# Products that nobody reads, between the token lists, ahead of the first scores and behind the first maxima, in an adaLN block with sparse attention and eight experts

## The diff under test

A helper `idle_products(count, width)` issues `count` bf16 products of a 128x128 weight with 128 x `width` columns (512 or 128) into a part of PSUM that holds nothing at the time. No engine waits for them and nothing reads what they write. They stand at five places of TensorE's program: five wide ones ahead of the first list, one wide one behind each of six lists, seven wide ones behind the lists, one narrow one behind each of the first 28 units, and four wide ones ahead of the first chunk. In all, 22 wide and 28 narrow products are added and nothing is removed.

```diff
+            def idle_products(count, width):
+
+                for _ in range(count):
+                    mm(ST[:, 1, 512:512 + P * width], identb[:, :],
+                       lowerb.rearrange("p (a c) -> p a c", a=1).to_broadcast([P, width, P]), start=True, stop=True)
+
             pe.wait_ge(kv_ready, NT // 2)
             pe.wait_ge(q_ready, 4 * PARTS)
+            idle_products(5, 4)
             for i in range(AHEAD):
                 index_mm(i)
                 row_to_partition(i)
+                idle_products(1, 4)
+            idle_products(7, 4)
...
             pe.wait_ge(qs_even, 96)
             for u in range(12):
                 score_unit(u)
+                idle_products(1, 1)
             pe.wait_ge(prepared0, 2)
...
             pe.wait_ge(kt_odd, 1)
             for u in range(12, LAST[0] + 5):
                 score_unit(u)
+                idle_products(1, 1)
             pe.wait_ge(q_ready, 4 * PARTS)
             turn_m(0)
             for u in range(LAST[0] + 5, LEAD):
                 score_unit(u)
+                idle_products(1, 1)
+            idle_products(4, 4)
```

## The computation

```python
h1 = relu(hidden_states @ r_w1.T + r_b1)
routing_scores = sigmoid(sigmoid(h1 @ r_w2.T + r_b2))
attn = einsum('bhqd,bhkd->bhqk', q, k) / sqrt(D)            # 16 heads, D = 8
_, top_idx = top_k(rs_t, k_keep)                             # 819 of 2048 tokens
sparse = where(keep[:, :, None, :], attn, NEG_INF)
out = einsum('bhqk,bhkd->bhqd', softmax(sparse), v)
...
expert_ids = argmax(softmax(x @ router_w.T))
output = sum over e of mask_e * (square(relu(x @ fc_e)) @ proj_e.T)
```

## The kernel as it stood

| what | value |
|---|---|
| median of 3 runs | 492.07 us (491.04 to 492.14) |
| the profiled execution | 491.75 us, span 489.9 us |
| granted clock of TensorE, mean | 0.884 |
| busy, share of the span | PE 84%, DVE 81%, ACT 65%, POOL 43% |

### One profiled run, no edit

One profiled execution on the slowest core, in us unless ns is written; L12 is line 12 of the kernel. 1 busy time (PEld: TensorE's weight loads), 2 busy tenths in 40 slices (PEclk: granted clock), 3 DMA queues, 4 the chain that ended last, 5 costly groups with the idle time before them and its releaser, 6 DMA issues.

```text
span 489.9 us, 11101 instructions
## 1 busy us (share of the span) xinstructions
PE 410.8 (84%) x4053; PEld 200.0 (41%) x4053; DVE 396.3 (81%) x1066; ACT 316.3 (65%) x488; POOL 213.0 (43%) x296
## 2 busy tenths in 40 slices
PE   3677485789999999999999999999999864199873
PEld 3342362223333334333433343333333244099862
DVE  8788977768999999999789969999999754646541
ACT  2425300158889888888678868888888942077652
POOL 3300087663433455358638624543004000377775
PEclk9888655559999999999999989999999975599998
DMA  8022610001121130120110010010000031022110
GB/s 262 1 96 77 174 26 7 8 24 26 27 79 25 29 79 27 59 48 25 50 36 2 8 37 4 7 38 3 3 2 3 24 97 55 21 73 62 60 32 17
DMA packets 20438, 21.22 MB, mean 43 GB/s; under 512 B 5964, under 2 KB 16016, under 8 KB 20384
## 3 DMA queue, kind: packets, MB, share of 16 engines
q1 hardware_dynamic: 14928, 16.12, 11.2%
q0 software_dynamic: 5168, 4.00, 3.8%
q10 hardware_dynamic: 288, 0.39, 0.3%
HBM read 14.41 MB, written 7.27 MB: 44 GB/s over the span
## 4 chain that ended last, share of the span: by engine, by line
PE 57%; DVE 20%; issue 7%; POOL 7%; ACT 4%; DMA 3%; POOLq 1%; DVEq 0%; ACTq 0%
PE OP L1534 18%; PE ST L1516 16%; DVE tile_max L1091 8%; POOL G L579 5%; PE ST L1666 3%; DMA KV<-rows_dram,owner 3%; PE SC L1655 3%; PE OP L1543 2%; DVE PR L961 2%; PE ST L1493 2%; PE SC L1471 1%; PE ST L1499 1%; PE SC L1469 1%; ACT PR L814 1%; ACT MT L781 1%
## 5 line engine op out<-in xcount | busy, mean ns | idle before, releaser
L1091 DVE TENSOR_REDUCE tile_max<-SC 128x1 f32<-128x410 f32 (+1 forms) x512 | 268.9, 577 | 27.5 <-PE SC L1469 23.9
L814 ACT ACTIVATE PR<-ST 128x1024 f32<-128x1024 f32 (+1 forms) x224 | 214.8, 961 | 29.3 <-PE ST L1516 26.6
L579 POOL DMA_INDIRECT G<-kv_dram,idx x104 | 107.9, 1038 | 133.0 <-ACT PR L814 68.9
L1534 PE MATMUL OP<-PR,VS 128*32 128x256 f32 x1536 | 124.3, 397 | 2.8 <-POOL VS L628 1.6
L1516 PE MATMUL ST<-QS,KT 51*128 51x512 bf16 (+1 forms) x416 | 121.9, 393 | 2.2 <-DMA QS<-MT 1.5
L1469 PE MATMUL SC<-KT,QS 48*128 48x410 bf16 x256 | 81.0, 359 | 2.2 <-ACT KT L774 1.0
L1516 PEld LDWEIGHTS ST<-QS,KT 51*128 51x128 bf16 (+1 forms) x416 | 29.7, 95 | 91.3 <-issue 62.9
L1534 PEld LDWEIGHTS OP<-PR,VS 128*32 128x32 f32 x1536 | 35.9, 110 | 36.7 <-ACT PR L814 23.7
L703 POOL DMA_INDIRECT KV<-rows_dram,owner x23 | 24.6, 1068 | 50.9 <-DVE owner L1297 44.2
L1471 PE MATMUL SC<-KT,QS 48*128 48x409 bf16 x128 | 45.6, 356 | 0.5 <-DVE tile_max L1091 0.3
L1473 PE MATMUL SC<-KT,QS 48*128 48x358 bf16 x128 | 43.2, 338 | 0.6 <-DVE tile_max L1091 0.5
(11 more groups left out here) (262 smaller groups left out, 536.7 us busy)
## 6 DMA issues: line engine op xcount, KB each, us to landing
kv_dram<-KV SPq DMA_DIRECT2D x4, 512.0 KB, 2.9
WE<-in_w_fc SPq DMA_DIRECT2D x8, 256.0 KB
WE<-in_w_proj SPq DMA_DIRECT2D x8, 256.0 KB
G<-kv_dram,idx POOLq DMA_INDIRECT x104, 2.3
q_parts_dram<-QP SPq DMA_DIRECT2D x3, 512.0 KB, 3.7
QS<-q_parts_dram SPq DMA_DIRECT2D x16, 96.0 KB
X<-in_x SPq DMA_DIRECT2D x4, 256.0 KB, 5.9
QS<-q_parts_dram SPq DMA_DIRECT2D x16, 64.0 KB
```

Of the source, the lines that this page charges most:

```text
L579: pool.indirect_dma_start(G[:, i % 2, slot_of(s), :], None, kv_dram, bass.IndirectOffsetOnAxis(ap=idx[:, i, s:s + 1].bitcast(U32), axis=0) ...
L814: nc.scalar.activation(PR[:, k, 0:cols], ST[:, (KSTEPS * n + k) % 2, 0:cols], ACT.Exp, scale=float(D) ** -0.5).then_inc(exp_done, 1)
L1091: v.tensor_reduce(tile_max[:, n % 2, at_col:at_col + 1], bank(RING_AT["unit", u])[:, 0:410 - f], AX.X, ALU.max).then_inc(s_reduced, 1)
L1534: last = mm(OP[32 * g:32 * g + 32, at_q:at_q + 256], VS[:, i % 2, tile, :], PR[:, k, 512 * e + at_q:512 * e + at_q + 256], start=first and ...
```

## On the chip

Change in run time: +0.81%.

The kernel after takes 495.74 us (median of 20 executions, 491.54 to 498.87) against 491.88 us for the kernel before (20 executions, 489.88 to 493.70). The ratio is 1.0081, 95% interval 1.0063 to 1.0098: slower by about 0.8%, or 3.9 us. The profiled execution took 496.57 us with a span of 494.7 us, and its mean granted clock was 0.889 against 0.884: slower with a slightly higher clock.

The account below looks back on a forecast made before the run. TensorE was taken to bound only from 102.6 to about 110 us, at clock 0.50. About half of a 2.9 us full-clock gain was expected: 492.07 - 1.4 = 490.7 us, range 488.5 to 492.9.

Parts of the forecast that it names:

- That TensorE does not bound ahead of 102.6 us: Before the first weighing TensorE idles, waiting for DVE's transposed keys and GpSimd's values; losses there matter only if outlasting the values.
- That the first scores start 1 to 2.5 us later: Lists come up to about 1.3 us later; seven products take 3.1 us where 2.3 us were idle.
- That most of this is hidden behind the wait for the values: Ahead of the first weighing, most of the first scores' 1 to 2.5 us delay disappears in TensorE's wait for GpSimd's copy.
- That the full clock between the first weighing and 109.8 us would give back about half of 2.9 us: From 102.6 to 109.8 us, full clock saves 4 x 0.44 + 3 x 0.39 = 2.9 us; about half expected.
- The way to the other side, 493.1 us: Clock stays at 0.50 to 110 us and late first scores outlast the values by some 1 us; slower had chance 0.14.

## Looking back

### Why the prediction was wrong

The main cause of the measured outcome: the added products occupied TensorE, at the low clock, on its way to the first weighing of values, for longer than the wait there could hide, and the full clock that they were to bring did not come before that weighing. The first weighing moved from 102.59 to 107.24 us, 4.65 us, and the span grew by 4.8 us (the profiled execution, 496.57 us, lies 0.8 us above the kernel's median). From the first weighing to the fourth group of weighing products both kernels need the same 6.97 us at clock 0.50, so nothing was lost or won in that stretch; behind it the delay stays between 4.1 and 5.0 us at every group to the last.

**The forecast was 490.7 us, 1.4 us less; measured were 495.74 us, 3.9 us more, outside the range of 488.5 to 492.9.**

**That TensorE does not bound ahead of 102.6 us.** True of the kernel before: it waited 2.34 us for DVE and 1.56 us for the values. It was used as if it stayed true. The prediction named the 22 wide and 28 narrow products but gave only the wide ones at the lists a price; the 28 narrow ones and the four ahead of the first chunk had none. This is the step that failed. The units ran at 0.49 us, the pace of DVE's maxima, where TensorE alone would need 0.34 us at the low clock. A narrow product doubled that to 0.68 us, and the units became bound by TensorE. Between the first score and the turn of the maxima that made the delay grow from 2.34 to 5.06 us. The low clock has its part in this: while it was at 1.00, for the first four units, a unit with its narrow product took 0.44 us and kept up with DVE. The four wide ones took 1.7 us where before stood a wait of 1.47 us, of which the slower units had already used up 1.0 us; the delay became 6.28 us. With the narrow products taken out of the kernel after, it took 493.29 us (ratio to before 1.0028, 1.0009 to 1.0048) and the first weighing came at 104.11 us; with the narrow products alone added to the kernel before it took 493.43 us (1.0037, 1.0016 to 1.0059) and the weighing came at 104.75. Each part alone costs 1.7 to 1.8 us and both together 3.9 by the medians. At the first chunk's scores the wide ones alone were 3.15 us late and the narrow ones alone 3.80; at the first weighing 1.52 and 2.16 us were left, so each lost some 1.6 us in the wait for the values. Both together came down from 6.28 to 4.65 us, by 1.6 us once: a wait can hide a delay only once.

**That the first scores start 1 to 2.5 us later.** Right: 2.34 us. Its parts were not: the last list came 1.8 us later, not up to 1.3, and the transposes and first scores ran faster, as the clock was at 1.00 from about 78 us. The gathers lost nothing: the values were ready at 101.60 us, 0.85 us earlier than before.

**That most of this is hidden behind the wait for the values.** Wrong in size: 1.56 us of wait stood against 6.28 us of delay, and 4.65 us came through.

**That the full clock between the first weighing and 109.8 us would give back about half of 2.9 us.** The size was nearly sound, the condition was not. Of the four groups of weighing that were counted only three lie wholly in the stretch, and 3 x 0.44 + 3 x 0.39 = 2.5 us. That is what was measured where the clock did rise before the weighing, in the kernel with its narrow products cut to 8 columns: there the stretch took 4.46 us instead of 6.97. The condition was a clock that rises early or midway in that stretch, with the wait for the values ahead of it as the only thing in its way. In the kernel after that wait was gone: TensorE was busy without a gap from 99 to 115 us, and yet the clock stayed at 0.50 until about 115.5 us, 8.3 us behind the first weighing; before it rose at about 110.1 us, 7.5 us behind it. The Trainium skill, page "TensorE: Matmul & The Clock Gate", part "The HAM clock gate", puts the clock down to how busy the array was of late. The traces bear this out in part. In the kernel after, 3.3 us of wide products back to back, from 74.92 us on, stood just ahead of the full clock at about 78 us; the same eight products stood in the kernel without the narrow ones and in the one without the four ahead of the first chunk, and there the clock stayed at 0.50. And where units alternated with narrow products, from 79.6 to 86.8 us, TensorE was busy without a gap, and the clock fell again at about 81.4 us. A row that says "busy" was not enough to tell.

**The way to the other side, 493.1 us.** The prediction's strongest way to a slower kernel had the mechanism: a clock that stays low and first scores that outlast the values, but with about 1 us where 4.65 us came.

**What would have worked.** With only the four wide products and three more inside the wait for the values the kernel took 489.52 us against 491.71 (0.9968, 0.9945 to 0.9991): in the profiled execution the clock was full from 104.5 us. The idea of the change was sound; the amount and the places were not. Whether the four are needed for it was not tried.

### What to carry to other kernels

Price every product that is added to an engine's fixed order, at the clock that holds there, and hold the new pace against that of the engine it feeds: here 0.49 us per unit was the pace of the maxima, and a narrow product took TensorE's own 0.34 us to 0.68, in 24 of the 28 units. An idle time downstream can be spent once; add up all delays on the way to it before calling any of them hidden. Products that are to bring the clock up belong inside measured waits directly ahead of the bound work, and should fill no more than those: four in a wait of 1.47 us with three in the next, of 1.56 us, gave 2.2 us; 50 of them in five places cost 3.9.

### What the runs showed of the hardware

A small product between products of other weights has a fixed cost beside its columns. At clock 0.50 TensorE alone needs 0.34 us for a unit, 0.68 us with a product of 128 columns behind each and 0.57 us with one of 8. So 120 columns cost about 0.11 us, and some 0.23 us come whatever the width: about half of it on the small product, half on the unit's product ahead of it (0.46 us to the next start instead of 0.34). The Trainium skill, page "TensorE: Matmul & The Clock Gate", section "Wait — 56ns, not 53.3ns?", gives 106.7 ns from start to start for 128 columns back to back at the low clock. The 0.11 us for the columns agrees; the whole cost of 0.34 us of a product standing between others is three times that.

Time and granted clock varied between executions of one kernel: the kernel after spread from 491.54 to 498.87 us, 7.3 us, with the highest mean clock of its 20 executions, 0.895, in the fastest and the lowest, 0.874, in the slowest; the kernel before spread from 489.88 to 493.70 us, 3.8 us. Four profiled kernels have the same TensorE program up to the eight wide products behind the last list, and these too: in the kernel after and in the one with narrow products of 8 columns the clock rose behind them, in the one without narrow products and in the one without the four ahead of the first chunk it did not. The same page, in its part "The HAM clock gate", says of the clock that its rise is "run-variable"; those four traces agree. A single profile, then, shows one course of the clock, and differences under a few microseconds need many executions.
